# Even-time context products, earlier soma outputs, and norm work moved to ScalarE in a conditioned residual layer

## The edit

The context of an odd time is the decay times the context of the even time before it, plus y of the odd time. The change computes the context's part of the gate only at even times (256 columns), and y's part with two sets of weights: Wg's rows of y for even times, and the sum of its rows of y and of the context (`wboth`) for odd times. ScalarE moves the context's product out of its bank, and VectorE adds it to the gate's bank, with the decay for odd times, ahead of the tanh. In `ys`, `xs_sgs` and the blended traces the times of a tile lie with the even ones first; `y` stays in the order of time. Two of the next tile's four soma outputs go ahead of the output layer, and the modulation product goes into it. ScalarE writes y + beta into the x buffer, and VectorE transposes that; before, GpSimd added beta. ScalarE takes the mean square of each output row by a Square with an accumulator, in place of `bn_stats` and `bn_aggr` on VectorE (the output weights are centred already in both kernels, and the centring in the norm goes).

The diff, cut to its core:

```diff
+        wboth = sb("wboth", [P, KT, 2, E], F32R)
...
-            def gate_of_y(o):
-                for k in range(KT):
-                    split_mm(psA[:, o], cols(wg, k, o), pair(ys, k), k == 0, False)
-
-            def gate_of_ctx(n, o):
+            def ctx_product(n, o):
                 for i, k in enumerate(CTX_ORDER):
                     if o == 0:
                         need(pe, ctx_lo, n * KT + i + 1)
-                    m = split_mm(psA[:, o], cols(wg, KT + k, o), pair(cts, k), False, i == KT - 1)
+                    m = split_mm(ctx_bank(n, o)[:, :HALF], cols(wg, KT + k, o), pair(ctx_even, k), i == 0, i == KT - 1)
+                m.then_inc(q_mm, 1)
+
+            def even_product(n, o):
+                for k in range(KT):
+                    split_mm(gate_bank(n, o)[:, :HALF], cols(wg, k, o), [ys[:, k, h, :HALF] for h in (HI, LO)],
+                             k == 0, k == KT - 1)
+
+            def odd_product(n, o):
+                for k in range(KT):
+                    m = split_mm(gate_bank(n, o)[:, HALF:], cols(wboth, k, o), [ys[:, k, h, HALF:] for h in (HI, LO)],
+                                 k == 0, k == KT - 1)
                 m.then_inc(g_mm, 1)
 
             def gate_layer(n):
                 for o in range(KT):
-                    need(pe, ln_centred, (n - 1) * KT + o + 1)
-                    gate_of_y(o)
-                    gate_of_ctx(n, o)
+                    if o == 1:
+                        need(pe, mod_sum, n + 1)
+                    if o >= 2:
+                        need(pe, q_kept, n * KT + o - 1)
+                    ctx_product(n, o)
+                    need(pe, ln_scaled, (n - 1) * KT + o + 1)
+                    even_product(n, o)
+                    odd_product(n, o)
...
-                subject_layer(n + 1)
+                subject_layer(n + 1, first)
                 temporal_layer(n, first)
                 hidden(n + 1)
+                if before_last:
+                    even_product(n + 1, 0)
+                    odd_product(n + 1, 0)
+                else:
+                    soma_layer(n + 1, (0, 1))
                 if first:
                     weights(END)
                 output_layer(n, early=(range(KT), range(KT)))
-                modulation(n + 1)
                 if not before_last:
-                    soma_layer(n + 1)
+                    soma_layer(n + 1, (2, 3))
...
+            def add_weights(k):
+                of_y, _, _ = staged(AT_G + k)
+                of_ctx, _, _ = staged(AT_G + KT + k)
+                dve.wait_ge(w_hi, AT_G + KT + k + 1)
+                dve.tensor_tensor(of_ctx, of_ctx, of_y, ALU.add).then_inc(both_sum, 1)
+
+            def low_both(k):
+                buf, _, _ = staged(AT_G + KT + k)
+                dve.wait_ge(both_hi, k + 1)
+                minus(wboth[:, k, LO], buf, wboth[:, k, HI]).then_inc(both_lo, 1)
+
+            def add_ctx(n, o):
+                need(dve, g_mm, n * KT + o + 1)
+                need(dve, q_kept, n * KT + o + 1)
+                bank = gate_bank(n, o)
+                if o < 2:
+                    times = timed(th[:, o])
+                    dve.tensor_tensor(times, apart(bank), times, ALU.add).then_inc(g_sum, 1)
+                else:
+                    need(dve, blended, n * KT + o - 1)
+                    dve.tensor_tensor(th[:, o % 2, EVEN], bank[:, :HALF], kept[:, o - 2], ALU.add)
+                    stt(th[:, o % 2, ODD], kept[:, o - 2], decay[:, 0:1], bank[:, HALF:], ALU.mult, ALU.add)\
+                        .then_inc(g_sum, 1)
...
+            def sum_squares(n, rows=KT, unread=th):
...
+                    act.activation(unread[:, j % 2 if unread is th else j], psA[:, j], ACT.Square, scale=E ** -0.5,
+                                   accum_out=mean_sq[:, j:j + 1]).then_inc(ln_squared, 1)
...
-                def centre(j):
-                    need(dve, ln_mv, n * KT + j + 1)
-                    stt(normed[:, j % 2], psA[:, j], mv[:, j, 0:1], gamma_b[:], ALU.subtract, ALU.mult)\
-                        .then_inc(ln_centred, 1)
+                def scale(j):
+                    need(dve, ln_squared, n * KT + j + 1)
+                    if j >= 2:
+                        need(dve, result, n * KT + j - 1)
+                    dve.tensor_tensor(normed[:, j % 2], psA[:, j], gamma_b[:], ALU.mult).then_inc(ln_scaled, 1)
```

More of the change, by code:

```diff
@@ L177, in need, with timed, apart @@
                 eng.wait_ge(semaphore, count)
+        def timed(ap):
+            return ap.rearrange("p (s two) -> p two s", two=2)
+        def apart(ap):
+            return ap.rearrange("p (two s) -> p two s", two=2)
         def bits(ap):
@@ L212, in build, with gate_bank, ctx_bank @@
         RES_DMAS = KT // PAIR * QUADS
+        last_turning = [t[:, 0:PAIR].rearrange("p i e -> p (i e)").rearrange("p (b i c) -> p b i c", b=P // QP, i=PAIR)
+                        for t in (soma, y)]
         last_halves = [(psA[:, KT - 1, :E // 2], slice(0, E // 2)), (psB[:, LAST_BANK[0], E // 2:], slice(E // 2, E))]
         def tr_slot(c):
-            return KT + c if c < 2 else c - 2
+            return c + 2 if c < 2 else c - 2
+        def gate_bank(n, o):
+            return psB[:, LAST_BANK[o]] if isinstance(n, int) and n == TILES - 1 else psA[:, o]
+        def ctx_bank(n, o):
+            if isinstance(n, int) and n == 0:
+                return psB[:, o % 2]
+            if isinstance(n, int) and n == TILES - 1:
+                return psB[:, LAST_BANK[o + 1]] if o + 1 < KT else psA[:, 0]
+            return psB[:, KT - 1 - o % 2]
         @block.sync
@@ L287, in _ @@
             sp.wait_ge(w_lo, END)
[L288 to L293, removed]
+            load_x(2)
+            spread_mod(1)
+            store(0)
+            residual(1)
+            load_x(3)
+            spread_mod(2)
+            store(1)
+            residual(2)
             sp.dma_start(xraw[:], w_subj[bass.ds(sid[1], 1)].rearrange("s k p e -> p (s k) e")).then_inc(w1_in, 16)
-            store(2)
             spread_mod(3)
@@ L298, in _ @@
             load_x(4)
+            store(2)
             residual(3)
             load_x(5)
[L301 to L305, removed]
+            with sp.Fori(3, 5) as n:
+                spread_mod(n + 1)
                 store(n)
-                spread_mod(n + 1)
                 residual(n + 1)
+                load_x(n + 3)
+            spread_mod(6)
+            store(5)
+            residual(6)
             spread_mod(7)
@@ L378, in modulation, with soma_layer @@
                 pe.matmul(bank, wn2[:, 1], h1s[:, LO], start=False, stop=True).then_inc(mod_mm, 1)
-            def soma_layer(n):
-                for o in range(KT):
+            def soma_layer(n, some):
+                for o in some:
                     if o == 1:
@@ L447, in last_gate_layer @@
             def last_gate_layer(n):
[L449 to L463, removed]
+                ctx_product(n, 0)
+                pe.wait_ge(h1_hi, n + 1)
+                ctx_product(n, 1)
+                pe.wait_ge(q_kept, n * KT + 1)
+                even_product(n, 1)
+                odd_product(n, 1)
+                pe.wait_ge(mod_sum, n + 1)
+                ctx_product(n, 2)
+                pe.wait_ge(q_kept, n * KT + 2)
+                even_product(n, 2)
+                odd_product(n, 2)
+                pe.wait_ge(ln_scaled, (n - 1) * KT + 1)
+                ctx_product(n, 3)
+                pe.wait_ge(q_kept, n * KT + 3)
+                even_product(n, 3)
+                odd_product(n, 3)
             def last_soma_layer(n):
-                pe.wait_ge(ln_centred, n * KT)
+                pe.wait_ge(ln_scaled, n * KT)
+                pe.wait_ge(q_kept, n * KT + KT)
                 for o in range(KT):
@@ L625, in split_out_weight, with split_x @@
                 act.activation(wout[:, k, HI], buf, ACT.Copy).then_inc(w_hi, 1)
-            def split_x(n):
+            def split_x(n, some=range(KT)):
                 need(act, x_in, n * 16)
                 need(act, o_mm, (n - 1) * KT)
-                for c in range(KT):
+                for c in some:
                     act.activation(xs_sgs[:, c, HI], xraw[:, c], ACT.Copy).then_inc(xh, 1)
@@ L642, in full_y0, with make_y, residual_with_beta @@
                     act.wait_ge(y_lo, o + 1)
[L643 to L647, removed]
+                    act.activation(timed(y[:, o]), apart(psB[:, o]), ACT.Identity, bias=bsubj[:, 0, o:o + 1])\
+                       .then_inc(y0_full, 1)
+            def make_y(n, b, first=False):
                 for o in range(KT):
                     need(act, l0_mm, n * KT + o + 1)
[L650 to L656, removed]
-                for o in range(KT):
+                    act.activation(ys[:, o, HI], psB[:, o], ACT.Identity, bias=bsubj[:, b, o:o + 1])
+                need(act, gated, n * KT)
+                if first:
+                    need(act, turned, n * KT)
+                for o in range(KT):
```

(169 more changed lines are left out.)

369 lines of the change are left out of this document (179 added, 190 removed).

## The program it belongs to

```python
y = x + (einsum('bnh,boh->bno', x, W) + b)                # subject layer
ctx = causal_ema(y, tau_ctx)                              # h[t] = a * h[t-1] + y[t]
wg = sigmoid(concat([y, ctx]) @ Wg.T + bg)                # gate layer, 1024 -> 512
gated = y * wg
h1 = gelu(y @ Wn1.T + bn1)                                # 512 -> 128
mod = 0.5 + sigmoid(h1 @ Wn2.T + bn2)                     # 128 -> 2
traces = [causal_ema(gated * mod[d], tau_d) for d in (0, 1)]
temporal = sum_d traces[d] * softmax(blend)[d]
gate = sigmoid(temporal @ Wtemp.T + btemp)                # temporal layer
soma = gelu(y @ Wsoma.T + bsoma)                          # soma layer
out = (soma * gate) @ Wout.T                              # output layer
result = y + (out - mean(out)) / sqrt(var(out) + 1e-5) * gamma + beta
```

## Where the time went without the edit

| quantity | value |
|---|---|
| time, median of 3 runs | 560.56 us (560.56 to 561.03) |
| the profiled execution's own time | 560.62 us |
| its span in the profile | 558.4 us |
| VectorE's `bn_stats` of the output rows | 31 x 689 ns |
| chain of work that ended last | TensorE 99% |
| granted TensorE clock, mean | 0.999 |

### Profiler output for the unedited kernel

How to read it: one execution, slowest core, us unless ns; L and a number is a source line. 1 busy time by engine, 2 the same in 40 slices (tenths; PEclk the granted TensorE clock), 3 DMA queues, 4 the chain that set the end, 5 groups by cost and what they waited for, 6 DMA issues and landing times.

```text
span 558.4 us, 7059 instructions
## 1 busy us (share of the span) xinstructions
PE 553.0 (99%) x2450; PEld 458.3 (82%) x2450; DVE 489.2 (88%) x746; ACT 227.2 (41%) x383; POOL 76.8 (14%) x101
## 2 busy tenths in 40 slices
PE   9999999999999999999999999999999999999996
PEld 7888888888888888888888888888888888888885
DVE  6799999898998979899897996979969799699976
ACT  6886544213533135341444115441163421623251
POOL 0000023100240004200052000520005100051002
PEclk9999999999999999999999999999999999999999
DMA  7843120413013400243002240021400311005102
GB/s 239 277 135 87 38 76 0 138 27 102 0 40 113 113 0 0 75 150 98 16 1 90 62 113 1 1 113 38 113 0 0 114 38 39 0 1 151 39 0 75
DMA packets 32634, 37.86 MB, mean 68 GB/s; under 512 B 2770, under 2 KB 19666, under 8 KB 32610
## 3 DMA queue, kind: packets, MB, share of 16 engines
q1 hardware_dynamic: 32178, 37.14, 22.1%
q10 hardware_dynamic: 432, 0.41, 0.2%
HBM read 20.73 MB, written 8.42 MB: 52 GB/s over the span
## 4 chain that ended last, share of the span: by engine, by line
PE 99%; POOLq 0%; ACT 0%; DVE 0%; DVEq 0%; issue 0%; POOL 0%
PE psA L324 15%; PE psA L323 15%; PE psA L325 15%; PE psB L325 12%; PE psB L323 12%; PE psB L324 12%; PE psA L500 5%; PE psA L499 5%; PE psA L503 5%; PE psA L587 1%; PE psB L347 1%; PE psB L348 0%; PE psA L531 0%; PE psB L351 0%; PE psA L528 0%; PE psA L527 0%
## 5 line engine op out<-in xcount | busy, mean ns | idle before, releaser
L913 POOL TENSOR_TENSOR res<-res,beta_b 128x512 f32<-128x512 f32 x28 | 51.3, 1863 | 384.7 <-DVE xs_sgs L956 384.7
L1098 DVE TENSOR_TENSOR_SCAN tr<-decay,tr_last,tr 128x512 f32<-128x512 f32 x64 | 78.5, 1269 | 0.0
L712 ACT ACTIVATE cts<-tr 128x512 fp32r<-128x512 f32 x32 | 20.3, 633 | 97.0 <-DVE tr L1105 96.8
L956 DVE TENSOR_TENSOR cts<-tr,cts 128x512 fp32r<-128x512 f32 x64 | 50.5, 792 | 5.6 <-ACT cts L712 5.6
L1034 DVE TENSOR_TENSOR_SCAN tr<-decay,ctx_last,y 128x512 f32<-128x512 f32 x32 | 53.4, 1709 | 0.0
L737 ACT ACTIVATE th<-psA,half_b 128x512 f32<-128x512 f32 x24 | 16.5, 689 | 80.3 <-PE psA L325 80.3
L953 DVE SCALAR_TENSOR_TENSOR tr<-th,blend,mod 128x512 f32<-128x512 f32 x64 | 45.3, 749 | 1.1
L325 PE MATMUL psB<-xs_sgs,wl 128*128 128x512 f32 x116 | 45.1, 389 | 0.0
L323 PE MATMUL psB<-xs_sgs,wl 128*128 128x512 f32 x116 | 45.1, 389 | 0.0
L324 PE MATMUL psB<-xs_sgs,wl 128*128 128x512 f32 x116 | 45.1, 389 | 0.0
L323 PE MATMUL psB<-ys,wsoma 128*128 128x512 f32 x112 | 43.6, 389 | 0.0
(11 more groups left out here) (211 smaller groups left out, 1263.7 us busy)
## 6 DMA issues: line engine op xcount, KB each, us to landing
res<-normed SPq DMA_DIRECT2D x64, 128.0 KB, 2.7
out<-res SPq DMA_DIRECT2D x31, 256.0 KB, 2.0
xraw<-in_x_t SPq DMA_DIRECT2D x7, 1024.0 KB, 5.4
mod<-mod_rows SPq DMA_DIRECT2D x8, 512.0 KB, 3.4
res<-in_w_g SPq DMA_DIRECT2D x4, 256.0 KB, 4.7
res<-in_w_temp SPq DMA_DIRECT2D x4, 256.0 KB, 3.6
xraw<-in_w_out SPq DMA_DIRECT2D x4, 256.0 KB, 3.6
xraw<-in_w_subj SPq DMA_DIRECT2D x1, 1024.0 KB, 5.3
```

What stands on the lines that cost most here:

```text
L712: act.activation(cts[:, tr_slot(c), HI], tr0[:, c % 2], ACT.Copy).then_inc(bl_hi, 1)
L913: pool.tensor_tensor(res[:, j], res[:, j], beta_b[:], ALU.add).then_inc(res_beta, 1)
L956: return dve.tensor_tensor(dst, a, bits(hi), ALU.subtract)
L1098: dve.tensor_tensor_scan(buf, decay[:, 1 + d:2 + d].to_broadcast([P, N]), buf, tr_last[:, d, c:c + 1], ALU.mult, ALU.add).then_inc(trace, 1)
```

## A guess before measuring

The prediction took TensorE to set the time, busy 553.0 of 558.4 us. From 560.6 us, a gate layer shorter by 36.5 us gives 524; waits add about 7, giving 531 us, range 523.5 to 543.

## Timing with the edit

Run time went down by 2.7%.

The changed kernel takes 545.47 us (545.00 to 546.14, 4 runs), the kernel before 560.56 us in the runs beside it: a ratio of 0.973, 95% interval 0.9713 to 0.9747. It is 15.1 us faster, less than half of the 36.5 us that its TensorE work was to save, and slower than the upper end of the forecast's range, 543 us.

What follows compares the result with a forecast made beforehand.

Steps and rivals of the forecast that it cites:

- TensorE's stream, -36.5 us over eight tiles: Gate layer, every tile: 144 matmuls of 256 columns replace 96 of 512, 21.7 to 17.1 us, 36.5 us less over eight tiles.
- Under 1 us of waiting per tile: Each tile: VectorE's chain from first tanh to last trace, some 31.5 us, just fits under 31.9 us of TensorE work.
- 2 to 5 us once in the first tile: First tile: TensorE waits while eight VectorE operations of about 0.7 us sum and split weights before the first odd product.
- The soma outputs ahead of the output layer, 5.4 us more for the soma gate's chain: Each tile: two soma outputs placed ahead of the output layer give the soma gate's chain 5.4 us more.
- The norm's move to ScalarE: Output rows' norm: the row statistics leave VectorE, helping its chain fit under TensorE's work; no separate size given.
- The strongest way to the other side: Every tile: strided reads and added additions lengthen VectorE's chain by over 5 us, about 566 us; slower given 0.05.

## Review

### Why the prediction was wrong

The prediction was 531 us, with a range of 523.5 to 543: 560.6, less 36.5 for TensorE's shorter gate layer, plus about 7 for waits, under 1 us per tile and 2 to 5 once in the first tile. It was 545.5. The direction and the source of the gain were right; but the kernel ended about 21 us above the 524 us that the shorter gate layer alone would give, not 7, and 14.4 of these are lost in the first tile.

**TensorE's stream, -36.5 us over eight tiles: right.** The gate layer takes 17.27 us instead of 21.76 in every tile where nothing else waits, 4.5 us less, and this is the main cause of the 15 us: with 36 matmuls put back into each gate layer, so that it is 21.6 us again, the kernel took 571.2 us, which is 25.7 us more than the changed kernel and 10.5 us more than the one before.

**Under 1 us of waiting per tile: right, but for one tile.** The prediction set VectorE's chain from the first gate to the last trace, 31.5 us, against 31.9 us of TensorE's work that covers it. In the middle tiles the chain takes 30.5 us, from the first addition to the last low part, and leaves 1.3 us of room (the 31.5 had 0.7 us too much: the row that it took for the last blended trace, at 336.96 us, is the low part already). Tiles 1, 2 and 4 to 7 lose at most 0.5 us each. Tile 3, the last of the first sequence, lost 4.05 us. The x buffer now holds three things there in turn (y + beta, the second sequence's weights, x), and the load of x was queued behind the modulation rows' transfer, so that VectorE stood still for 4.0 us ahead of that tile's traces. With the load ahead of the transfer the temporal layer of that tile took 10.88 us instead of 14.93, and the kernel 542.9 us. The forecast had no term for the boundary.

**2 to 5 us once in the first tile: this is the step that failed; it was 14.4.** The tile was to save 4.5 us and took 9.9 us more. The prediction had the right work there, eight VectorE operations for the summed weights, 35.98 to 41.24 us, but it counted only how long TensorE would wait for the weights. That wait came, 3.1 us and 1.3 us of lower clock behind it. What it did not ask is whether the first tile's chain on VectorE had room for a later start. It had 1.6 us: before, its traces ended at 70.0 us, and TensorE needed them at 71.6. Now the first addition stood at 48.7 us, where the traces had begun at 41.7, and the chain from there was 32.3 us long instead of 28.3; the traces ended at 81.05, and TensorE, which with its shorter gate layer could have used them 4.5 us earlier than before, waited.

That VectorE's chain sets this tile is shown by six kernels in which the first addition came between 13.5 and 19.7 us after the tile's start: the tile ended 60.4 to 60.5 us behind that addition in each. TensorE's own losses there cost nothing on top: with 4.3 us more of matmuls in that gate layer the tile took 79.0 us instead of 78.3.

Of the 7.0 us by which the chain starts later, the sums are 5.3, a wait for ScalarE's split of x 1.1 and a wait for the modulation rows 1.5, less 0.9 because the work ahead of the sums is shorter. With the summing and splitting left out, which also let the rows out early, the kernel took 539.5 us, 6.0 us less. The rows were queued behind a weight load that had come to wait for the sums; sent ahead of it, with the sums kept, they gave 543.5 us, 1.9 us less, so the sums are worth 3 to 4 us beyond that. With both transfers early, the rows in the first tile and x in tile 3, it took 539.3 us.

That the chain itself is 4.1 us longer is read from the trace and was not undone by a run: the first addition and the tanh behind it take 1.5 us, the other three additions 2.1, and the transposes among the traces 0.3 more than before. With the sums left out, and the rows early, the tile still took 73.9 us instead of the 64.0 of the middle tiles, so the larger part of its loss is not the sums: it is this longer chain, the 4.5 us of saving, for which the tile had room for only 1.6, and 2.6 us by which the chain still began later than before, now behind ScalarE.

What is left of the 21 us is about 1 us in tiles 1, 6 and 7, 0.6 us of gate layers a little longer than forecast, and 1.0 us behind the last matmul, whose cause stays open.

**The soma outputs ahead of the output layer, 5.4 us more for the soma gate's chain: not needed in the middle tiles.** With all four behind the output layer the kernel took 546.3 us, within the changed kernel's spread, and the middle tiles took the same 64.0 us. In the first tile two new waits came, 2.2 us in all.

**The norm's move to ScalarE** was not undone by itself, so whether the middle tiles would keep their 1.3 us of room without it stays open.

**The strongest way to the other side,** a chain of VectorE more than 5 us longer in every tile, did not come: VectorE's operations on strided operands of 512 columns took what they took before, 0.68 to 0.69 us, but for the transposes, 1.15 us instead of 1.07.

### What to carry to other kernels

A saving on the engine that bounds a loop comes through tile by tile, and only where the second engine has room in that tile: find the tile with the least room, here the first, where setup work still shares the engine, and price every operation that the change puts there as a shift of that tile's whole chain, not as one wait. A buffer that gets a second use, or a load that gets a new wait, also holds up whatever is queued behind it; read the DMA queue's order at the seams of the loop, where a sequence ends or weights change. And a critical chain through a transfer doesn't say what its removal gives: here it was 1.9 us for a transfer issued 9 us earlier, since VectorE's own queue ended only 1.5 us before it.

### What the runs showed of the hardware

TensorE's clock fell after a short wait. The timeline of TensorE in the changed kernel, first tile:

```profile
37.89 0.28 PE L356 MATMUL psB<-cts,wg 128*128 128x256 f32 x1
41.30 0.58 PE L354 MATMUL psA<-ys,wboth 128*128 128x256 f32 x1 [3.14 <-DVE wboth L1059]
41.68 0.41 PE L355 MATMUL psA<-ys,wboth 128*128 128x256 f32 x1
41.90 0.41 PE L356 MATMUL psA<-ys,wboth 128*128 128x256 f32 x1
...
44.45 0.37 PE L356 MATMUL psA<-ys,wboth 128*128 128x256 f32 x1
44.66 0.28 PE L354 MATMUL psA<-ys,wboth 128*128 128x256 f32 x1
44.78 0.28 PE L355 MATMUL psA<-ys,wboth 128*128 128x256 f32 x1
```

Behind 3.14 us of standing still fourteen matmuls started 0.21 us apart instead of 0.12 (41.68 to 44.66 us), as at 1.2 GHz instead of 2.4: another 1.3 us of TensorE's stream for that wait, 4.4 in all, though none of the kernel's time here, since TensorE then waited for VectorE anyway. The granted clock of this stage was 0.93, and 0.89 in the temporal layer of tile 3, where behind 1.87 us of standing still the matmuls of 512 columns started 0.43 us apart instead of 0.23 for 3 us; in the undisturbed stages it was 1.00. Not every wait did this: in the first tile, behind 2.10 us (56.64 us) and 2.37 us (76.61 us) of standing still, matmuls of 512 columns started 0.23 to 0.24 us apart, and the granted clock of the temporal layer there, with 4.7 us of standing still, was 1.00.

A matmul of 256 columns costs 0.120 us and one of 512 columns 0.227 us (10.88 us for 48), both with the weights changed for each. The Trainium skill, in "TensorE: Matmul & The Clock Gate", section "Wait — 56ns, not 53.3ns?", gives the start-to-start time of back-to-back matmuls at the full clock as the columns at 2.4 GHz and about 2.5 ns. That would be 109 and 216 ns, and the gate layer 15.7 instead of 20.7 us, an estimate from that page; the traces here show about 11 ns more for either, and the measurement decides.
